# Attention on one core: the work on earlier images in small steps, normalisation on ScalarE, split of the maxima on GpSimd

## The edit

Each engine does the work on the image before in smaller steps, placed behind single fills. PE turns the attended rows in two steps (pair 3), projects in four (pairs 4 and 5), and turns the normalised rows and makes the gates in pairs 0 and 1 of the image after. VectorE's residual and statistics take seven steps from pair 5 to pair 7. The normalisation, `u2 = t2 * rstd + shift`, is made by ScalarE in pair 7, from a shift that GpSimd makes beside the inverse deviation. VectorE only transposes a quad's maxima; GpSimd splits them into two bf16 parts, behind the masks of a pair. `mx` has two buffers, and a quad's normalisation (`normalise`) comes one fill later. The stores of the sum and of the normalised rows are two steps. The core of the diff:

```diff
+    BACK = ((4, 2), (4, 3), (4, 4), (5, 0))
+    RESIDUAL = ((5, 1), (5, 3), (6, 0), (6, 1), (6, 2), (6, 3), (7, 0))
+    NORM = ((7, 2), (7, 3))
+    GATES = ((2, 0), (2, 2), (2, 3), (2, 4))
...
+            def store_sum(b):
                 sp.wait_ge(s.t2_ready, 2 * b + 2)
                 sp.dma_start(acc_v[b], t2[:, :, :]).then_inc(s.t2_stored, 16)
+
+            def store_normed(b):
                 sp.wait_ge(s.u2_ready, b + 1)
                 sp.dma_start(u2_v[b], u2[:, :, :]).then_inc(s.u2_stored, 16)
...
-                if j == 7 and past(b, 1):
-                    store_back(b - 1)
+                if j == 6 and past(b, 1):
+                    store_sum(b - 1)
+                if j == 0 and past(b, 2):
+                    store_normed(b - 2)
...
+            def turn_attended(b, slot, k):
+                if k == 0:
                     pe.wait_ge(s.o_read, QUADS * (b + 1))
-                    if past(b, 1):
+                    if b >= 1:
                         pe.wait_ge(s.gate_ready, b)
-                    for k in range(KC):
-                        for t in range(NB):
-                            mm = pe.transpose(back_ps[:, k, t * P:(t + 1) * P], attn[slot][:, t, k * P:(k + 1) * P],
-                                              keep.ident[:, :])
-                    mm.then_inc(s.aT_done, 1)
-                elif piece == 1:
-                    pe.wait_ge(s.aT_ready, b + 1)
+                for t in range(NB):
+                    mm = pe.transpose(back_ps[:, k, t * P:(t + 1) * P], attn[slot][:, t, k * P:(k + 1) * P], keep.ident[:, :])
+                mm.then_inc(s.aT_done, 1)
+
+            def project_back(b, t):
+                if t == 0:
+                    pe.wait_ge(s.aT_ready, KC * (b + 1))
+                for k in range(KC):
+                    mm = pe.matmul(y_ps[:, t, :], aT[:, k, t * P:(t + 1) * P], keep.wout[:, k, :],
+                                   start=(k == 0), stop=(k == KC - 1))
+                if t % 2:
+                    mm.then_inc(s.y_done, 1)
+
+            def turn_normed(b, k):
+                if k == 0:
+                    pe.wait_ge(s.u2_ready, b + 1)
+                for t in range(NB):
+                    mm = pe.transpose(back_ps[:, k, t * P:(t + 1) * P], u2[:, t, k * P:(k + 1) * P], keep.ident[:, :])
+                mm.then_inc(s.u2T_done, 1)
+
+            def gates(b):
+                pe.wait_ge(s.u2T_ready, KC * (b + 1))
+                for k in range(KC):
                     for t in range(NB):
-                        for k in range(KC):
-                            mm = pe.matmul(y_ps[:, t, :], aT[:, k, t * P:(t + 1) * P], keep.wout[:, k, :],
-                                           start=(k == 0), stop=(k == KC - 1))
-                    mm.then_inc(s.y_done, 1)
-                elif piece == 2:
-                    pe.wait_ge(s.u2_ready, b + 1)
-                    for k in range(KC):
-                        for t in range(NB):
-                            mm = pe.transpose(back_ps[:, k, t * P:(t + 1) * P], u2[:, t, k * P:(k + 1) * P],
-                                              keep.ident[:, :])
-                    mm.then_inc(s.u2T_done, 1)
-                else:
-                    pe.wait_ge(s.u2T_ready, b + 1)
-                    for k in range(KC):
-                        for t in range(NB):
-                            mm = pe.matmul(gateT_ps[t * EC:(t + 1) * EC, :], keep.wgT[:, k, :], u2T[:, k, t * P:(t + 1) * P],
-                                           start=(k == 0), stop=(k == KC - 1))
-                    mm.then_inc(s.gateT_done, 1)
...
+                    if b >= 1 and (j, f) in ((3, 3), (3, 4)):
+                        turn_attended(b - 1, 1 - slot, f - 3)
+                    if b >= 1 and (j, f) in BACK:
+                        project_back(b - 1, BACK.index((j, f)))
+                    if b >= 2 and j == 0 and f in (1, 3):
+                        turn_normed(b - 2, f // 2)
+                    if b >= 2 and (j, f) == (1, 1):
+                        gates(b - 2)
+                    if b >= 2 and (j, f) == (1, 4):
+                        turn_gates(b - 2)
...
-                if past(b, 1) and j in (3, 4, 6, 7):
-                    back(b - 1, 1 - slot, (3, 4, 6, 7).index(j))
...
+            def read_turned(b, k):
+                act.wait_ge(s.aT_done, KC * b + k + 1)
+                nc.scalar.copy(aT[:, k, :], back_ps[:, k, :]).then_inc(s.aT_ready, 1)
+
+            def read_normed(b, k):
+                act.wait_ge(s.u2T_done, KC * b + k + 1)
+                nc.scalar.copy(u2T[:, k, :], back_ps[:, k, :]).then_inc(s.u2T_ready, 1)
...
+            def norm(b, half):
+                if half == 0:
+                    act.wait_ge(s.rstd2_ready, b + 1)
+                    if past(b, 1):
+                        act.wait_ge(s.u2_stored, 16 * b)
+                for t in range(2 * half, 2 * half + 2):
+                    last = nc.scalar.activation(u2[:, t, :], t2[:, t, :], ACT.Identity, bias=shift[:, t:t + 1],
+                                                scale=rstd[:, t:t + 1])
+                if half == 1:
+                    last.then_inc(s.u2_ready, 1)
...
+                    if b >= 1 and j == 4 and f < 2:
+                        read_turned(b - 1, f)
+                    if b >= 1 and (j, f) in NORM:
+                        norm(b - 1, NORM.index((j, f)))
+                    if b >= 2 and j == 0 and f in (2, 4):
+                        read_normed(b - 2, f // 2 - 1)
+                    if b >= 2 and (j, f) == (1, 3):
+                        read_gates(b - 2)
+                    if b >= 2 and (j, f) == (2, 1):
+                        exp_gates(b - 2)
...
 
                 unit = QUADS * b + quad
                 dve.wait_ge(s.max_done, FILLS * 2 * (unit + 1))
-                link = chain(dve, s.max_step, 2, unit)
-                link(nc.vector.transpose(mxT[:, :], mx[:, :]))
-                if past(b, 1) or quad > 1:
-                    dve.wait_ge(mrow_loaded[quad % 2], ROW_LOADS * (QUADS // 2 * b + quad // 2))
-                high, low = mrow[quad % 2][:, 0, :], mrow[quad % 2][:, 1, :]
-                link(nc.vector.tensor_copy(high, mxT[:, :]))
-                nc.vector.tensor_tensor(low, mxT[:, :], high, ALU.subtract).then_inc(s.mrow_ready, 1)
+                if past(b, 1) or quad > 0:
+                    dve.wait_ge(s.mrow_ready, unit)
+                nc.vector.transpose(mxT[:, :], mx[quad % 2][:, :]).then_inc(s.max_turned, 1)
...
-            def residual(b, f):
-
-                half = slice(f % 2 * NB // 2, (f % 2 + 1) * NB // 2)
-                if f == 0:
-                    dve.wait_ge(s.y_done, b + 1)
-                    dve.wait_ge(s.x1b_loaded, 16 * (b + 1))
-                    if past(b, 1):
-                        dve.wait_ge(s.t2_stored, 16 * b)
-                if f < 2:
+            def residual(b, i):
+
+                if i < 2:
+                    half = slice(i * 2, i * 2 + 2)
+                    dve.wait_ge(s.y_done, 2 * b + i + 1)
+                    if i == 0:
+                        dve.wait_ge(s.x1b_loaded, 16 * (b + 1))
+                        if b >= 1:
+                            dve.wait_ge(s.t2_stored, 16 * b)
                     nc.vector.tensor_tensor(t2[:, half, :], y_ps[:, half, :], x1b[:, half, :], ALU.add)\
                         .then_inc(s.t2_ready, 1)
-                elif f < 4:
-                    dve.wait_ge(s.t2_ready, 2 * b + f - 1)
-                    for t in range(NB)[half]:
-                        last = nc.vector.bn_stats(stats[:, t, :], t2[:, t, :])
-                    last.then_inc(s.t2_step, 1)
+                elif i < 6:
+                    t = i - 2
+                    dve.wait_ge(s.t2_ready, 2 * b + t // 2 + 1)
+                    nc.vector.bn_stats(stats[:, t, :], t2[:, t, :]).then_inc(s.t2_step, 1)
                 else:
-                    wait_apart(dve, s.t2_step, 2 * b + 2, keep.passed)
+                    dve.wait_ge(s.t2_step, NB * (b + 1))
                     for t in range(NB):
                         last = nc.vector.bn_aggr(mv[:, t, :], stats[:, t, :])
                     last.then_inc(s.mv2_ready, 1)
-
-            def norm(b, f):
-
-                if f in (1, 2):
-                    if f == 1:
-                        dve.wait_ge(s.rstd2_ready, b + 1)
-                        if past(b, 1):
-                            dve.wait_ge(s.u2_stored, 16 * b)
-                    for t in range((f - 1) * 2, f * 2):
-                        last = nc.vector.tensor_scalar(u2[:, t, :], t2[:, t, :], mv[:, t, 0:1], rstd[:, t:t + 1],
-                                                       ALU.subtract, ALU.mult)
-                    if f == 2:
-                        last.then_inc(s.u2_ready, 1)
...
-                    if past(b, 1) and j in (5, 6):
-                        (residual, norm)[j - 5](b - 1, f)
-                    if past(b, 2) and j == 1:
```

(142 more changed lines are left out.)

5 lines of the change are left out of this document (1 added, 4 removed).

## What the kernel has to compute

```python
x = conv_ref(x, ...)                      # non-local block
t = to_tokens(x)                          # 16 x 512 x 256
t = t + attn_ref(ln_t(t), w_qkv, b_qkv, w_out, b_out)
t = t + ffn_ref(ln_t(t), Wg, W1, b1, W2, b2)

# attn_ref: 16 heads of 16
scores = einsum('bhqd,bhkd->bhqk', q, k) * scale
scores = where(causal, scores, -inf)
attn = einsum('bhqk,bhkd->bhqd', softmax(scores), v)
return attn @ w_out + b_out
# ffn_ref begins with: softmax(x @ Wg.T)  (the gates)
```

## Baseline

| what | before |
|---|---|
| median of three runs | 2070.9 us |
| the profiled execution: time, span | 2076.89 us, 2075.2 us |
| PE busy over the span | 1869.8 us (90%) |
| VectorE busy | 1295.3 us (62%) |
| ScalarE busy | 986.5 us (48%) |
| GpSimd busy | 835.5 us (40%) |
| maxima, custom instruction, L1076 VectorE | 446.5 us in 1024, 485 ns each |
| sums for the maxima, L906 PE | 261.4 us in 1024, idle before 61.4 us |
| scores, L922 PE | 252.4 us in 1024, idle before 5.9 us |
| exponentials, L1054 ScalarE | 363.0 us in 640, 599 ns each |

### Profiler output for the unedited kernel

How to read it: one execution, slowest core, us unless ns; L and a number is a source line. 1 busy time by engine, 2 the same in 40 slices (tenths; PEclk the granted TensorE clock), 3 DMA queues, 4 the chain that set the end, 5 groups by cost and what they waited for, 6 DMA issues and landing times. The chain is left out here.

```text
span 2075.2 us, 33837 instructions
## 1 busy us (share of the span) xinstructions
PE 1869.8 (90%) x12215; PEld 1299.7 (63%) x12215; DVE 1295.3 (62%) x4064; ACT 986.5 (48%) x1714; POOL 835.5 (40%) x1169
## 2 busy tenths in 40 slices
PE   6999999968999999999999933999999999999996
PEld 3667776652444444444444422888888898889985
DVE  3565666638878877888888656454555555555553
ACT  1455544433556555556556612454445544454430
POOL 2455555553333333333333302344445444444421
PEclk9999999977999999999999976999999999999997
DMA  2266666673454454445444213242333333332356
GB/s 67 92 214 216 215 212 209 203 263 104 113 146 133 122 136 122 133 113 144 133 124 132 74 41 112 33 90 42 84 67 71 65 62 69 67 89 42 46 159 213
DMA packets 181694, 247.40 MB, mean 119 GB/s; under 512 B 29197, under 2 KB 144406, under 8 KB 175383
## 3 DMA queue, kind: packets, MB, share of 16 engines
q1 hardware_dynamic: 155604, 210.74, 33.2%
q0 software_dynamic: 24576, 33.57, 9.9%
q10 hardware_dynamic: 1348, 0.93, 0.1%
HBM read 127.20 MB, written 117.44 MB: 118 GB/s over the span
## 5 line engine op out<-in xcount | busy, mean ns | idle before, releaser
L1076 DVE CUSTOM_DVE_ANT_0 sums_seen<-s_ps,future 128x512 bf16<-128x512 f32 (+3 forms) x1024 | 446.5, 485 | 113.6 <-PE s_ps L906 111.0
L1054 ACT ACTIVATE prob<-s_ps 128x512 f32<-128x512 f32 x640 | 363.0, 599 | 292.5 <-PE s_ps L922 287.8
L1218 POOL TENSOR_SCALAR_AFFINE_SELECT prob<-prob 128x256 f32<-128x256 f32 (+1 forms) x640 | 231.7, 363 | 452.8 <-ACT prob L1054 442.8
L1447 PE MATMUL out_ps<-w_part,h_part 128*128 128x256 f32 x3072 | 365.7, 280 | 10.9 <-DVE out_part L1592 10.9
L1431 PE MATMUL h_ps<-exT_part,w_part 128*128 128x512 f32 x1536 | 363.4, 396 | 7.0 <-DVE exT_part L1547 7.0
L1447 PEld LDWEIGHTS out_ps<-w_part,h_part 128*128 128x128 f32 x3072 | 358.1, 189 | 12.5 <-DVE out_part L1592 12.5
L1391 POOL DMA_INDIRECT acc<-out,rows x128 | 201.9, 1577 | 404.5 <-DVE out L1595 394.5
L1431 PEld LDWEIGHTS h_ps<-exT_part,w_part 128*128 128x128 f32 x1536 | 289.5, 190 | 69.8 <-DVE exT_part L1547 7.6
L1492 ACT ACTIVATE h_raw<-h_ps,b 128x512 f32<-128x512 f32 x256 | 176.3, 688 | 311.2 <-issue 202.2
L906 PE MATMUL s_ps<-k_stack,q_stack 96*128 96x512 bf16 (+3 forms) x1024 | 261.4, 318 | 61.4 <-DVE mx L1076 47.3
L1571 DVE TENSOR_TENSOR h_part<-h_raw,h_part 128x512 fp32r<-128x512 f32 x256 | 177.2, 692 | 197.7 <-ACT h_part L1492 197.7
(11 more groups left out here) (182 smaller groups left out, 2304.4 us busy)
## 6 DMA issues: line engine op xcount, KB each, us to landing
qk_dram<-qk_parts SPq DMA_DIRECT2D x64, 384.0 KB, 3.4
q_stack<-qk_dram SPq DMA_DIRECT2D x32, 768.0 KB, 6.3
k_stack<-qk_dram SPq DMA_DIRECT2D x32, 768.0 KB, 8.8
qk_dram<-qk_parts SPq DMA_DIRECT2D x64, 256.0 KB, 3.4
v_dram<-v_out SPq DMA_DIRECT2D x16, 1024.0 KB, 5.8
v<-v_dram SPq DMA_DIRECT2D x16, 1024.0 KB, 5.7
w_raw<-in_W SPq DMA_DIRECT2D x16, 1024.0 KB, 5.9
x_in<-in_x SPq DMA_DIRECT2D x16, 512.0 KB, 6.8
```

Of the source, the lines that this page charges most:

```text
L1054: nc.scalar.activation(prob[:, j % SLOTS, f, :], s2_ps[:, (j * FILLS + f) % 2, :], ACT.Exp, scale=DK ** -0.5).then_inc(s.e_done, 1)
L1076: last = nc.vector.tensor_tensor_reduce(spare[2 * x + n][:, 0:size], s1_ps[:, x, col:col + size], keep.future[:, N - size:N], 1.0, MASKED, ...
L1218: nc.gpsimd.affine_select(out=block, in_=block, compare_op=ALU.is_ge, fill=0.0, base=0, pattern=[[0, len(cols)], [1, P]][2 - len(block.sha ...
L1447: mm = pe.matmul(out_ps[:, i % 2, 0:C], h1[g % 2][a][:, f, i * P:(i + 1) * P], w2[c][:, f, :], start=(f == 0 and j == 0), stop=(f == FB - ...
```

## On the chip

The edit hardly moved the run time (+0.48%).

The changed kernel takes 2081.9 us (median of five runs, 2081.0 to 2083.8) beside 2072.5 us for the kernel before: a ratio of 1.0048, with a 95% interval of 1.0033 to 1.0062. Forecast was 2034 us, in a range that ended at 2062.

A forecast was written before the change was run, and what follows sets the result against it. PE was taken to set the attention stage's pace, VectorE close behind. Shorter waits and regained clock, 2.6 us an image or 39 us over 15 images, less two or three after the last, gave 2034 us, range 2005 to 2062.

The forecast's parts named there:

- PE's waits for VectorE's maxima: Attention stage: PE's waits before its sums for the maxima, 3.2 us an image, were to fall to 1.7 us.
- far rival: Pair 7: ScalarE waits for GpSimd's power and PE for ScalarE's copies; 3.5 us an image gives 2084 us; slower 0.07.
- forecast for the loop: Attention stage: 2.6 us an image from shorter waits and regained clock, 39 us over the 15 images that overlap others.
- gain in clock: Attention stage: fewer waits standing together were to give back about 1.1 of 2.2 us an image of lost clock.
- relief of VectorE: Attention stage: normalisation and split of the maxima, with a cast, leave VectorE, 3.1 us an image.
- series of smaller steps: After the last image: the smaller steps stand in series and lose two or three microseconds of the gain.

## Afterwards

### Why the prediction was wrong

**The main cause of the outcome, in the loop: the waits did not go, they changed hands.** The loop is the stretch from the first exponential of the attention to the last. An image in it is worked off in eight pairs of heads (0 to 7), a pair in five fills (0 to 4) of a PSUM bank. The forecast was that PE's waits for VectorE's maxima would fall from 3.2 to 1.7 us an image. They did better: 13.3 us in a window of 515 us (600 to 1115 us of the span), 1.2 us an image. But PE's wait for ScalarE's exponentials rose from 2.4 to 24.8 us in the same window, and the sum stayed (38.3 us, then 38.1 us). The step that failed is that I priced this new wait at nothing in the sum and kept it as the far rival, with a chance of 0.07 for slower. It comes from a chain in pair 7: VectorE's last statistics, GpSimd's power (1.04 us) and three small steps around it, then ScalarE's normalisation, which stands behind fill 2 of that pair, before the shift is there. With only that placement moved one fill later the kernel took 2064.7 us instead of 2081.9; PE's wait for ScalarE in the window was 13.0 us and the loop 692.4 us instead of 711.1. That one fill was worth 18.7 us, of the 42 us that lie between the forecast for the loop (39 us shorter) and what it measured (3 us longer).

The rival, a slower kernel by this same chain, had the right mechanism, and its 2084 us came close to the measured 2081.9, but partly by luck: it had 3.5 us an image of new waits, where PE's wait for ScalarE rose by 22.4 us in 11.3 images, 2.0 us an image. It kept all of the gain in clock, which did not come, and left out the longer tail.

**Which engine normalises was not the question.** I had counted the normalisation, about 1.6 us an image, as relief of VectorE. With the normalisation put back on VectorE at the same place, and nothing else changed, the kernel took 2083.0 us; PE waited 38.9 us in the window, all for VectorE, which now waited for GpSimd's result itself (9.5 us). On ScalarE each of the four activations took 590 ns against 407 ns on VectorE before, 26.1 us in the window or 2.2 us an image, in the engine that frees the scores' banks; I had not put a price on that. It is the smaller part: with the normalisation one fill later ScalarE had the same 26.1 us of it. The Trainium skill ("ScalarE: Activation LUTs", "What ACT_TABLE_LOAD costs") has a base of 186 ns, 0.833 ns for an element and about 93 ns for each operand that is a pointer to one value a partition; for 256 elements, with scale and bias both such pointers, that is an estimate of 585 ns by that page, and the trace's 590 ns agree.

**The clock gave nothing back.** I took 1.1 us an image for fewer clusters of waits. The granted clock of the window is 0.95 before and after, and PE's own work in the loop took 655.4 us before and 655.5 us after. The clusters moved like the waits: the one of 0.32, 0.82 and 0.66 us for VectorE's maxima, in pairs 5 and 6, shrank to waits of 0.60 and 0.31 us, and one of 1.28 and 0.78 us for ScalarE's exponentials came behind pair 7, in PE's first two fills of the next image. The level fell behind such a cluster there too: in the changed kernel after waits of 1.30 and 0.78 us the score matmul at 884.97 us takes 0.61 us, where the one at 883.60 us took 0.38 us. The Trainium skill ("TensorE: Matmul & The Clock Gate", "Wait — 56ns, not 53.3ns?") has the start-to-start of 512 columns at 215.7 ns at 2.4 GHz and 426.7 ns at 1.2 GHz; in the changed kernel's trace two neighbours of 512 columns start 0.22 us apart at the one level (883.60 and 883.82 us) and 0.43 us at the other (749.70 and 750.13 us), and agree.

**The tail was mis-sized.** Two to three microseconds of loss behind the last image were in the forecast; it is 7.8 us (26.5 to 34.3 us from the last exponential to the first MAX8 of the routing). The main reason is not the series of smaller steps that I named. The new plan turns an image's normalised rows and makes its gates one image later, beside the pairs of the image after next, so behind the last pair two images have this work left (in the kernel before, only the last turning of image 14's gates), and the PSUM banks let the last one's begin only when the other is through. With image 14's part left out the tail was 27.6 us, so it accounts for 6.7 of the 7.8 us. Exchanging the order of image 14's turning and the last image's values did nothing (34.0 us), and with the normalisation on VectorE the tail was 35.9 us. PE's granted clock in the tail is lower too, 0.65 against 0.80: the last output projection took 5.19 us against 3.72 us.

**What was right.** The waits for VectorE's maxima fell, and the part that takes the maxima's split off VectorE is worth time. The split of the maxima on GpSimd with two buffers, alone in the kernel before, took it from 2073.4 to 2063.6 us and left the tail at 26.5 us; relief and second buffer were not tried apart. By its time the whole change adds nothing to that even with the normalisation one fill later (2064.7 us): its tail is 9.3 us longer, and its loop, by one execution of each, 1.3 us shorter (692.4 against 693.7 us). The split's execution was 3.5 us under its median and the other at its median, so some microseconds more in the loop are not excluded. PE waits less with the whole change (25.7 against 34.4 us in the window) but is busy longer over the same loop, 650.3 against 646.5 us. Putting the projection back in one block, in the kernel with the later normalisation, brought its matmuls from 48.1 to 40.9 us, raised PE's wait for maxima from 12.7 to 18.1 us, and left the loop at 692.1 us.

Together, over the whole loop (one execution each; idle is the loop less PE's busy time):

| kernel | loop, us | PE busy | PE idle |
|---|---|---|---|
| before | 708.1 | 655.4 | 52.7 |
| changed | 711.1 | 655.5 | 55.6 |
| normalisation one fill later | 692.4 | 650.3 | 42.1 |
| that, with the projection in one block | 692.1 | 642.5 | 49.6 |
| split of the maxima alone | 693.7 | 646.5 | 47.2 |

The forecast was 39 us off the loop, 22.5 of waits (1.5 us for each of 15 images) and 16.5 of clock (1.1 us each). Measured were 3 us more: no less idle time and no less work. With the better placement it was 16 us less, 10.6 of idle time and 5.1 of PE's own work, so both terms were also too large.

What stays open: what sets the clock's share. With the split alone PE's same 5003 matmuls took 8.9 us less at a granted clock of 0.96 in the window instead of 0.95, though the waits in the loop fell only from 49.3 to 44.0 us; and with the projection in one block the granted clock was 0.98 though PE stood idle longer. There the turning behind waits of 0.50 and 0.59 us (787.99 us) takes 0.66 us, while with four pieces the turning behind the same two waits (875.37 us) takes 1.12 us.

### What to carry to other kernels

When work moves to another engine, ask first what it waits for at the place where it is put, and who waits behind it: an engine in program order hands a wait of a side chain on to the one that sets the pace, whoever it is, and a single position later can be worth more than the move. When steps are deferred to a later round, count the rounds that are left over at the end, and look for buffers that force them into series. And try the parts of a large change one by one: here its smallest part alone was as fast as the best kernel with all of it.

### What the runs showed of the hardware that was not expected

A [128 x 256] activation with a bias and a scale for each partition takes 590 ns on ScalarE, hardly less than a [128 x 512] exponential with an immediate scale (600 ns), and 183 ns more than the same work as one VectorE instruction (407 ns). Sixteen matmuls of 256 columns cost 3.45 us up to the start of the next in one block (912.19 to 915.64 us in the kernel before). In four pieces between the scores they cost 0.97, 0.92, 0.97 and 0.86 us (the changed kernel, from 909.17, 910.58, 912.60 and 914.45 us), 3.72 us together, so about 0.3 us more an image for the same work. The busy time counts more, 48.1 against 39.8 us in 11 images or 0.75 us an image, so it overstates what the pieces cost. Behind the same two waits TensorE's clock fell to its lower level in one kernel and not in another (the turning of 1.12 and 0.66 us above): the wait just before does not settle the level alone.
